# Splitting the scaling of exponentials between two maxima, and moving the value copies to ScalarE, in 16x64-head attention

## What was changed

VectorE scales the exponentials of pair n - 1 in two parts. Those of the first head now stand between the two maxima of pair n, right behind the reciprocal; those of the second head stand where all stood before. This holds for both layers. In the unmasked layer the projected values are copied out of PSUM by ScalarE and no longer by VectorE; in ScalarE's order of a turn they come last, behind the exponentials and the weighed values.

```diff
 # read(job) of VectorE
-                elif kind == "V":
+                elif kind == "V" and causal:
...
-            def normalise(n):
+            def normalise(n, r):
                 dve.wait_ge(inverted, n + 1)
-                for r in range(2):
-                    for t in range(TB):
-                        part = pr[n % NPR][:, r, t, 0:(t + 1) * P if causal else S]
-                        ins = nc.vector.tensor_scalar(part, part, inv[:, n % 4, t, r:r + 1], None, ALU.mult)
-                    ins.then_inc(normalised, 1)
+                for t in range(TB):
+                    part = pr[n % NPR][:, r, t, 0:(t + 1) * P if causal else S]
+                    ins = nc.vector.tensor_scalar(part, part, inv[:, n % 4, t, r:r + 1], None, ALU.mult)
+                ins.then_inc(normalised, 1)
...
                     maximum(n, 0)
                 if 0 <= n - 1 < NN:
                     invert(n - 1)
+                    normalise(n - 1, 0)
                 if 0 <= n < NN:
                     maximum(n, 1)
                 if 0 <= n - 1 < NN:
-                    normalise(n - 1)
+                    normalise(n - 1, 1)
...
 # read(job) of ScalarE
-                if kind in "OV" or kind == "P" and not causal:
+                if kind == "O" or kind == "V" and causal or kind == "P" and not causal:
                     return
...
+                elif kind == "V":
+                    half, t = j // 2, j % 2
+                    wait(act, pv_done, NP * (b - 1))
+                    nc.scalar.copy(V[b % 2][:, t, half * 512:(half + 1) * 512], bank[:].rearrange("p a c -> p (a c)")).then_inc(free, 1)
```

## What the kernel has to compute

```python
# layer L2_attn (masked), on the layer-normed x
q = (x @ Wq).reshape(B, N, H, Dh).transpose(0, 2, 1, 3)
k, v = ...                      # from x @ Wkv, in the same shape
s = jnp.einsum('bhid,bhjd->bhij', q * scale, k)
gm = jax.lax.stop_gradient(jnp.max(s, axis=-1, keepdims=True))
p = jnp.where(causal_mask, 0.0, jnp.exp(s - gm))
num = jnp.einsum('bhij,bhjd->bhid', p, v)
out = num / (jnp.sum(p, axis=-1, keepdims=True) + EPS)
out = out.transpose(0, 2, 1, 3).reshape(B, N, H * Dh)
return out @ Wo + bo

# layer L3_attn (unmasked)
c_q = h @ w_down_q.T            # 64 latent channels
c_kv = h @ w_down_kv.T
q, k, v = ...                   # up-projected to 16 heads of 64
q = _apply_rope_subspace(q, DR)
k = _apply_rope_subspace(k, DR)
attn = jax.nn.softmax(jnp.einsum('bhqd,bhkd->bhqk', q, k) * scale, axis=-1)
out = jnp.einsum('bhqk,bhkd->bhqd', attn, v)
```

## Where the time went without the edit

| | us |
|---|---|
| median of three runs | 2182.0 |
| profiled execution, its own time | 2189.72 |
| its span in the trace | 2187.7 |
| TensorE matmuls busy in the span | 1930.2 |
| VectorE busy | 1435.7 |
| ScalarE busy | 1122.0 |
| masked layer, 1060 to 1290 us (230.00): TensorE busy | 225.44 |
| the same: VectorE, ScalarE busy | 159.44, 139.42 |
| unmasked layer, 1600 to 1800 us (200.00): TensorE busy | 184.68 |
| the same: VectorE, ScalarE, GpSimd busy | 148.82, 122.97, 69.04 |

### One profiled run, no edit

The page is one execution under the profiler, slowest core; times in us unless marked ns, Lnnn a source line. Parts: engine busy times, 40 slices in busy tenths (PEclk is TensorE's granted clock), DMA queues, the critical chain, the costliest instruction groups (busy, mean ns, idle before and its releaser), DMA issues. The chain is left out here.

```text
span 2187.7 us, 36756 instructions
## 1 busy us (share of the span) xinstructions
PE 1930.2 (88%) x12191; PEld 1151.3 (53%) x12191; DVE 1435.7 (66%) x3509; ACT 1122.0 (51%) x2883; POOL 626.8 (29%) x837
## 2 busy tenths in 40 slices
PE   6789999989997789867999998897999998799996
PEld 3534454434443455545666666665666666344443
DVE  6468889745453665477776666665777777567673
ACT  5325555543431566343656564432666656267663
POOL 7454432111102441300010000634333332433312
PEclk9859999999998798887999999986999999599998
DMA  1043231098661331001000000101000000443321
GB/s 43 19 101 84 49 88 45 2 209 192 156 156 30 95 89 40 26 11 35 4 1 1 2 1 8 32 22 46 1 1 1 1 1 1 108 98 79 78 55 31
DMA packets 118056, 111.91 MB, mean 51 GB/s; under 512 B 56165, under 2 KB 93840, under 8 KB 115856
## 3 DMA queue, kind: packets, MB, share of 16 engines
q1 hardware_dynamic: 79984, 91.76, 17.5%
q0 software_dynamic: 4608, 16.78, 3.1%
q10 hardware_dynamic: 33280, 1.05, 0.7%
HBM read 93.36 MB, written 15.20 MB: 50 GB/s over the span
## 5 line engine op out<-in xcount | busy, mean ns | idle before, releaser
L1123 DVE TENSOR_REDUCE L_xattn_mx<-L_xattn_psS 128x1 f32<-128x512 f32 x512 | 326.4, 683 | 119.9 <-PE L_xattn_psS L1261 116.1
L1371 ACT ACTIVATE L_xattn_PT<-L_xattn_psT 128x512 f32<-128x512 f32 x512 | 283.3, 600 | 96.1 <-PE L_xattn_psT L1273 90.4
L742 ACT ACTIVATE L_attn_pr<-L_attn_psS,L_attn_negm 128x256 f32<-128x256 f32 (+1 forms) x512 | 221.9, 445 | 150.1 <-DVE L_attn_negm L513 115.5
L1261 PE MATMUL L_xattn_psS<-L_xattn_KR,L_xattn_QR 72*128 72x512 bf16 x512 | 213.6, 423 | 33.2 <-DMA L_xattn_QR<-L_xattn_q_parts 16.7
L513 DVE TENSOR_REDUCE L_attn_negm<-L_attn_psS 128x2 f32<-128x512 f32 x256 | 172.7, 675 | 74.8 <-PE L_attn_psS L648 74.8
L1273 PE MATMUL L_xattn_psT<-L_xattn_QR,L_xattn_KR 75*128 75x256 bf16 x1024 | 199.3, 280 | 3.8 <-ACT L_xattn_PT L1371 1.8
L1287 PE MATMUL L_xattn_psO<-L_xattn_PT,L_xattn_V 128*32 128x256 f32 x2048 | 192.0, 397 | 3.1 <-ACT L_xattn_PT L1371 1.1
L2293 DVE TENSOR_TENSOR L_ffn_act<-L_ffn_act,L_ffn_cwb 128x512 f32<-128x512 f32 x128 | 85.2, 689 | 100.9 <-ACT L_ffn_act L2461 76.4
L648 PE MATMUL L_attn_psS<-L_attn_qk 64*128 64x256 f32 x1024 | 144.9, 400 | 6.5 <-ACT L_attn_pr L742 6.5
L2461 ACT ACTIVATE L_ffn_act<-L_ffn_psU 128x512 f32<-128x512 f32 (+1 forms) x132 | 78.4, 597 | 131.9 <-PE L_ffn_psU L2392 128.1
L445 POOL TENSOR_TENSOR L_attn_qk<-L_attn_rotc,L_attn_rots 128x512 f32<-128x512 f32 x64 | 81.0, 1266 | 222.4 <-DVE L_attn_rots L502 146.8
(11 more groups left out here) (622 smaller groups left out, 3733.2 us busy)
## 6 DMA issues: line engine op xcount, KB each, us to landing
L_ffn_cwb<-L_ffn_weights_by_expert SPq DMA_DIRECT2D x32, 512.0 KB
L_ffn_cwb<-L_ffn_weights_by_expert POOLq DMA_DIRECT2D x32, 512.0 KB, 10.0
L_xattn_KR<-L_xattn_k_parts SPq DMA_DIRECT2D x84, 192.0 KB
L_xattn_QR<-L_xattn_q_parts SPq DMA_DIRECT2D x28, 288.0 KB
L_xattn_k_parts<-L_xattn_ks SPq DMA_DIRECT2D x48, 128.0 KB, 2.4
L_attn_QR<-L_attn_q_parts SPq DMA_DIRECT2D x14, 288.0 KB
L_attn_KR<-L_attn_k_parts SPq DMA_DIRECT2D x42, 96.0 KB
L_xattn_q_parts<-L_xattn_qs SPq DMA_DIRECT2D x48, 64.0 KB, 2.1
```

The lines of the kernel that those rows point to most:

```text
L742: ins = nc.scalar.activation(pr[n % NPR][:, r, t, 0:width], psS[(2 * n + r) % 3][:, t, 0:width], ACT.Exp, bias=negm[:, n % 4, t, r:r + 1], ...
L1123: nc.vector.reduce_max(mx[:, b % 2, u, hd:hd + 1], psS[n % 2][:], AX.X).then_inc(s_used, 1)
L1261: ins = nc.tensor.matmul(psS[n % 2][:, i * keys:(i + 1) * keys], QR[b % NB][0:PAIR, hd, t * P:(t + 1) * P], KR[b % NB][0:PAIR, hd, :], sta ...
L1371: nc.scalar.activation(PT[n % NPT][:, 2 * u:2 * u + 2], psT[i % NPS][:], ACT.Exp).then_inc(exp_ready, 1)
```

## On the chip

The kernel now needs 0.52% more time.

The changed kernel took 2196.75 us (median of nine runs, 2189.32 to 2203.59), the kernel before 2182.82 us (nine runs, 2173.22 to 2192.83). The ratio is 1.0052, 95% interval 1.0031 to 1.0073: 0.5% slower, about 11 us by the ratio and 14 us by the medians.

What follows compares the result with a forecast made beforehand. TensorE was taken to bound both layers, so its waits lengthen the kernel almost one for one. 2182 + 8 (masked) + 3 (unmasked) - 3 (value copies), less a little absorbed by other waits, gave 2189 us, range 2175 to 2200.

Steps and rivals of the forecast that it cites:

- The masked layer, forecast at +8 us: Masked layer: second maximum ends 0.15 to 0.2 us late for TensorE's mask product in 48 of 64 pairs, +8 us.
- The value copies, forecast at -3 us: Unmasked layer: value copies moved from VectorE to ScalarE save about 0.2 us in 16 pairs, -3 us.
- the split in the unmasked layer, forecast at +3 us: Unmasked layer: second head's transposes still need VectorE's whole sequence, which ends about 0.1 us later, about +3 us.
- The way to the other side, 2173 us: Late maximum hidden in masked layer, unmasked waits of about 10 us mostly vanish: 2173 us; chance of over 0.3% faster 0.14.

## Looking back

### Why the prediction had the direction and the masked layer right and the unmasked layer too small

**The main cause.** In the masked layer the second maximum came 0.2 us too late for TensorE, which stood that long at the mask product that follows it. In the five of eight turns that have a value or output job the wait lengthened the turn: a sequence of eight pairs took 41.0 us and not 40.0, and the layer 7.4 us more. With the mask product of the second head moved behind the further job, and VectorE's late maximum left as it was, a sequence took 40.04 us. In the unmasked layer the same order ended the second head's scaling 0.14 us later, and a sequence rose by 0.95 us, 7.8 us over the layer, of which the moved value copies gave 2.9 us back. Together that is 12 us, beside a measured ratio that stands for 11 us. What made both too late was the reciprocal, which the first head's scaling must await: with the reciprocal ahead of the first maximum and the split kept, a masked sequence took 40.02 us and an unmasked one 42.73 us, less than the 43.56 us of before and the 43.12 with the copies moved alone.

**The masked layer, forecast at +8 us, measured +7.4 us; the mechanism was right.** The forecast counted VectorE's rows from the first maximum to the end of the second and found it 0.15 to 0.2 us behind TensorE's mask product in some 48 of 64 turns. The traces show a delay of that size, +0.17 to +0.21 us, but in five turns of eight, which makes 40 of 64. The count was too high, and the full 0.2 us a turn made up for most of it. With the split put into the masked layer alone the kernel took 2196.48 us against 2187.71, ratio 1.0039. The turns without a value or output job kept their 4.36 us, within 0.04. Before the change TensorE's matmuls waited for ScalarE's exponentials about three times a sequence (4.1 us in 16 waits), and after it no more. That this wait took the delay in is inferred from the two lists of waits.

**The value copies, forecast at -3 us, were right.** Alone they shortened an unmasked sequence from 43.56 to 43.12 us, 2.9 us over the layer; TensorE's wait for them fell from 0.57 to 0.36 us in each job. The copies did stand ahead of those of turned probabilities on ScalarE, and TensorE felt little of it: the turn that follows each value job grew by about 0.05 us.

**The step that failed is a size: the split in the unmasked layer, forecast at +3 us, measured 7.8 us.** The mechanism was the forecast one. TensorE can use the first head's scaled exponentials at once, but its transposes finish with the second head's, whose end is set by VectorE's whole sequence. The forecast took 0.1 us in some of the turns. The traces show the sequence 0.14 us longer (2.40 to 2.54 us from the start of the first maximum to the end of the last scaling), and seven turns of eight grew by it: with the value copies moved in both kernels, six turns rose by 0.14 to 0.15 us, one (with an output job) by 0.07, and only the one behind the second value job stayed. With +7.4, +7.8 and -2.9 the sum is +12 us; the forecast had +7.

**Where the 0.14 us come from.** Before the change the second maximum did not need the reciprocal, and its row starts 0.09 us before the reciprocal's ends (1155.21 and 1155.30 us). After it, the scaling needs it and starts 0.04 us behind its end (1153.99 and 1153.95 us). The row of 0.17 us cost 0.08 us of VectorE's time from start to start where nothing depended on it and costs 0.21 us now. It is not the scaling as such: with the reciprocal taken first, the scaling starts 0.08 us before the end of the maximum ahead of it (1157.23 and 1157.31 us). In the masked layer the scaling adds to this: the second maximum starts 0.59 us later than before, measured from the first, and TensorE waits about 0.2 of them; with the reciprocal taken first it starts 0.37 us later, and TensorE waits for none. In the Trainium skill, the page "Perfetto Trace Analysis" (section "Per-instruction lifecycle") has a VectorE instruction's end as the moment when its writes are acknowledged, with the semaphore's way to its waiter still to come; the 0.04 us between end and start agree with that. The page "VectorE: DVE Perf Modes" (section "The DRAIN you can't avoid") of the Trainium skill says of a chain of eight copies that the semaphore costs nothing extra. That was measured on copies. For this short reciprocal, whose result the next instruction needs, the trace shows otherwise: waiting for it costs 0.13 us more than not waiting, and here the measurement decides.

**The way to the other side, 2173 us, did not come true, but half of its mechanism exists.** It had the late maximum hidden in the masked layer and the waits for copies and scaled exponentials gone in the unmasked one. TensorE does lose its wait for scaled exponentials, but only where the reciprocal is taken before the first maximum; that kernel took 2171.38 us. The wait for copies fell only to 0.36 us in each job.

### What to carry to other kernels

Before work is put between two steps of a busy engine, count to the consumer of the second step, with the slack read from both timelines: a second maximum 0.37 us later did no harm here, and one 0.59 us later did. A short instruction can cost more when the next one needs its result (0.21 us here, not 0.08), so take it where its engine idles anyway, ahead of work that does not need it. When a consumer needs both halves of a result, making the first half earlier gives nothing if the second half gets later.

### What was not expected of the hardware

Three things, by their numbers. The turns of both layers repeat within 0.01 us from sequence to sequence, but for single turns up to 0.35 us longer, and a masked sequence took 40.00 to 40.02 us in three kernels. So effects of 0.05 us a turn can be read from single traces, while the time of a whole kernel spread over 10 to 20 us in nine or more executions. A VectorE reciprocal of 128x4 elements takes 0.08 us of the engine's time from start to start when the next instruction is independent and 0.21 us when it waits for the result. Part of that spread comes with the granted clock: in the two profiled executions the same unchanged layers took 155.6 us between two marks at a mean clock of 0.95 in their middle (after) and 167.7 us at 0.82 (before).
